# Token mixer: GpSimd multiplies half of the tokens of one product of the kernel generation, from the third group on

## Chip, cores and metric

One Trainium2 chip, one core. The metric is the device time of one execution in microseconds (us). Engines: PE is TensorE, DVE is VectorE, ACT is ScalarE, POOL is GpSimd, SP is SyncE.

## What is computed

A transformer block on x of 16 batches x 256 tokens x 64 states x 2. Its first stage makes the input of the other two: a diagonal state-space kernel, evaluated at 256 positions, which are the features of the attention behind it.

```python
dt = exp(log_dt); A = -exp(inv_A_real) + 1j * A_imag      # 256 tokens h, 64 states n
dA = (1 + A*dt/2) / (1 - A*dt/2)
V = exp(log(dA)[:, :, None] * arange(256))                # powers of dA
h = 2 * einsum('chn,hnl->chl', C * B, V).real             # 16 batches c, tokens h, features l
h = h + attention(layernorm(h))                           # 16 heads of 16, 4 key heads
h = h + ffn(layernorm(h))                                 # shared expert, routed ones by a condition
```

Only the einsum of the fourth line (generation) is touched by the change.

## The kernel before

**Generation.** The 256 tokens are worked through in 16 groups of 16, with two buffers (`half` 0 and 1) of four products each (`prod[half][0..3]`, 128 partitions x 16 tokens x 64). Every power of dA is split into an inner part (64 values, itself a product of 8 by 8) and an outer part (4 values, of which the first is 1).

Per group g:
- DVE (`group`, lines 1169 to 1188) waits until the matmuls of group g-2 are done (`gen_mm`, line 1172; they free the buffer). It then makes four products. Two of 128x896 elements (line 1179) multiply `high` by `low`, both in SBUF, into `prod[half][0]` and `[1]`. Two of 128x768 (line 1187) multiply the inputs `ca` and `cb` (in SBUF) by the outer powers `gain_ps` (in PSUM) into `prod[half][2]` and `[3]`. Each raises `multiplied`.
- GpSimd (`group`, lines 912 to 916) waits for the first two products (`multiplied` at 4g+2) and adds `prod[half][1]` to `prod[half][0]` in two halves of 8 tokens, 128x448 each, all in SBUF (line 916). Each raises `summed`.
- ScalarE fills in the columns of power 0 (`edges`, lines 706 to 708).
- PE (`group`, lines 390 to 395) waits for all four products (`multiplied` at 4g+4), the edges and, in two steps, for `summed`. It runs 32 matmuls (line 385) into `max_ps` or `exp_ps`.
- ScalarE copies the result to `h_feat` (line 756) in four pieces.

Ahead of the groups, DVE makes the powers for its own 128 tokens in each half of the partitions. ScalarE spreads them: `outer` (lines 711 to 715) copies the outer powers into `gain_ps` in four pieces for each half of the tokens, with the sign of the imaginary part turned for the upper partitions. In SBUF the outer powers exist only in `gain[:, :, first]`, spread over partitions otherwise than in `gain_ps`; its second half is unused.

Groups 0 and 1 stand written out on PE and DVE, the others in a loop of two groups a turn. GpSimd's loop held all 16 groups, ScalarE's the first 14.

**Order.** Every engine works its instructions in the order of the program; between engines there are only semaphores. GpSimd issues no DMA, SP none during the groups.

**After generation** comes the attention and feed-forward part, one batch a step, in an order written out by hand for every engine. The lines of it that the prediction speaks of are DVE's line 1362 (a subtraction, both operands in SBUF) and GpSimd's lines 965 to 996 (rotation, third part and bias of the queries).

Of the kernel before, what the change touches and what calls it, by code (L numbers as in the profile page):

```python
# [26 lines left out]
ALU = mybir.AluOpType  # L27
AX = mybir.AxisListType

P = 128  # L30
CH, SEQ, NS = 16, 256, 64
D = 256
TT = SEQ // P
A_N, B_N = 4, 64
# [19 lines left out]
GH = 8  # L54
GROUPS = P // GH
# [33 lines left out]
def vit_block_kernel(nc, xh, log_dt, pole, wqkv, bqkv, wo, bo, ws1, ws2, w1, w2, wr,  # L89
                     cos_t, sin_t, ident_d, out):  # L90
    with ExitStack() as ctx:
        def sb(name, shape, dt=F32):
            return ctx.enter_context(nc.sbuf_tensor(name, shape, dt))

        def sem(name):
            return ctx.enter_context(nc.semaphore(name))
# [6 lines left out]
        arena = sb("arena", [P, 12032])  # L103
# [41 lines left out]
        HH = SEQ // 2  # L145
# [5 lines left out]
        high = family(8, 4096, arena)  # L151
        gain = arena[:, 8192:10240].rearrange("p (r h a) -> p r h a", r=2, a=A_N)

        par_sb = arena[:, 10240:10240 + 5 * HH].rearrange("p (k h) -> p k h", k=5)
        hall_flat = h_all[:].rearrange("p c t f -> p (c t f)")
        ca = hall_flat[:, 0:4096].rearrange("p (c h) -> p c h", c=CH)
        cb = hall_flat[:, 4096:8192].rearrange("p (c h) -> p c h", c=CH)
        prod = [[region[:, (4 * i + k) * GC:(4 * i + k + 1) * GC] for k in range(4)] for i in range(2)]
# [41 lines left out]
        gain_ps = rest_ps[:].rearrange("p b n -> p (b n)").rearrange("p (r h a) -> p r h a", r=2, a=A_N)  # L200
# [4 lines left out]
        ld_dt, ld_par, ld_c, ld_w, ld_id, ld_q = (sem(f"ld_{n}") for n in ("dt", "par", "c", "w", "id", "q"))  # L205
# [4 lines left out]
        chain = sem("chain")  # L210
        families = sem("families")
        spread = sem("spread")
        multiplied = sem("multiplied")
        summed = sem("summed")
        gen_mm, gen_ev, gen_far = sem("gen_mm"), sem("gen_ev"), sem("gen_far")
# [45 lines left out]
        def last_rows(k, t):  # L261

            banks = gen_ps[1][:].rearrange("p b (h m) -> p b h m", h=GH // 2)
            rows = banks[B_N * t:B_N * (t + 1), k, :, 64 * t:64 * t + 64].rearrange("p h (c k e) -> p h c k e", k=2, e=2)
            return rows, slice(P - GH + k * (GH // 2), P - GH + (k + 1) * (GH // 2))
# [109 lines left out]
        def _(pe):  # L375


            def generate(g, half, by_bank):
                r1, l1, l2 = (prod[half][k].rearrange("p (h m) -> p h m", h=GH) for k in (0, 2, 3))
                banks = gen_ps[half][:].rearrange("p b (h m) -> p (b h) m", h=GH // 2)  # L380
                for h in range(GH):
                    if h % (GH // 2) == 0:
                        pe.wait_ge(summed, 2 * g + 1 + h // (GH // 2))
                    for n, l in enumerate((l1, l2)):
                        last = pe.matmul(banks[:, h, :], r1[:, h, :], l[:, h, :], start=(n == 0), stop=(n == 1))  # L385
                    if by_bank and h == GH // 2 - 1:
                        last.then_inc(gen_mm, 1)
                last.then_inc(gen_mm, 1)

            def group(g, half, by_bank=False):  # L390
                pe.wait_ge(multiplied, 4 * g + 4)
                pe.wait_ge(edged, 3 * g + 3)
                if not (isinstance(g, int) and g < 2):
                    pe.wait_ge(gen_ev, 4 * g - 4)
                generate(g, half, by_bank)
# [31 lines left out]
            for g in range(2):  # L427
                group(g, g)
            with pe.Fori(1, GROUPS // 2 - 1) as i:
                for half in range(2):  # L430
                    group(2 * i + half, half)
            for half in range(2):
                group(GROUPS - 2 + half, half, by_bank=(half == 1))
# [238 lines left out]
            with if_routed(pe):  # L672
                with pe.Fori(0, NE) as e:
                    pe.wait_ge(ex_w, e * 32 + 32)
                    centered([misc[2][:, FF * k:FF * (k + 1)] for k in range(2)], w1_e).then_inc(ex_cm, 1)
                    with pe.Fori(0, CH) as c:
                        n = e * CH + c
# [15 lines left out]
        def _(act):  # L693
# [5 lines left out]
            lo, hi = slice(0, NS), slice(NS, P)  # L699
            first, second = slice(0, HH), slice(HH, SEQ)  # L700
# [43 lines left out]
            act.wait_ge(spread, 17)  # L744
            act.wait_ge(far_high, 32)
            act.wait_ge(prep_mm, 3)

            def group(g, half):
                act.wait_ge(gen_mm, g + 1)
                banks = gen_ps[half][:].rearrange("p b (h m) -> p (b h) m", h=GH // 2)  # L750
                span = slice(g * GH, (g + 1) * GH) if isinstance(g, int) else bass.ds(g * GH, GH)
                for t in range(TT):
                    rows = banks[B_N * t:B_N * (t + 1), :, 64 * t:64 * t + 64].rearrange("p h (c k e) -> p h c k e", k=2, e=2)
                    for e in range(2):
                        dst = h_feat[B_N * e:B_N * (e + 1), :, t, :, span]
                        act.copy(dst.rearrange("p c k h -> p h c k"), rows[:, :, :, :, e]).then_inc(gen_ev, 1)
# [6 lines left out]
            for k in range(2):  # L763
                act.wait_ge(gen_mm, GROUPS + k)
                rows, span = last_rows(k, 0)
# [128 lines left out]
        def _(pool):  # L894
# [15 lines left out]
            pool.memset(carrier[:], 0.0).then_inc(consts, 1)  # L910

            def group(g, half):
                pool.wait_ge(multiplied, 4 * g + 2)
                r1, r2 = (prod[half][k].rearrange("p (h n) -> p h n", h=2 * GH)[:, :, 8:64] for k in range(2))
                for part in (slice(0, GH), slice(GH, 2 * GH)):
                    pool.tensor_tensor(r1[:, part], r1[:, part], r2[:, part], ALU.add).then_inc(summed, 1)  # L916

            with pool.Fori(0, GROUPS // 2) as i:
                for half in range(2):
                    group(2 * i + half, half)  # L920
            pool.wait_ge(ld_w, 16 * 4)
# [125 lines left out]
        def _(dve):  # L1047
# [12 lines left out]
            first = slice(0, HH)  # L1060
# [108 lines left out]
            def group(g, half):  # L1169

                if not (isinstance(g, int) and g < 2):
                    dve.wait_ge(gen_mm, g - 1)
                hs = slice(g * 2 * GH, (g + 1) * 2 * GH) if isinstance(g, int) else bass.ds(g * 2 * GH, 2 * GH)
                n = 2 * GH
                for r in range(2):
                    shape = [P, n, 7, 8]
                    xs = high[:, 1:8, r, hs].rearrange("p (m o) h -> p h m o", o=1).to_broadcast(shape)
                    ys = low[:, r, hs, :].rearrange("p h (o m) -> p h o m", o=1).to_broadcast(shape)
                    dve.tensor_tensor(prod[half][r].rearrange("p (h i j) -> p h i j", h=n, i=8)[:, :, 1:8, :], xs, ys,  # L1179
                                      ALU.mult).then_inc(multiplied, 1)  # L1180
                if isinstance(g, int) and g == 0:
                    dve.wait_ge(spread, 12)
                for r, c in enumerate((ca, cb)):
                    shape = [P, n, CH, A_N - 1]
                    xs = c[:, :, hs].rearrange("p (c o) h -> p h c o", o=1).to_broadcast(shape)
                    ys = gain_ps[:, r, hs, 1:A_N].rearrange("p h (o m) -> p h o m", o=1).to_broadcast(shape)
                    dve.tensor_tensor(prod[half][2 + r].rearrange("p (h c a) -> p h c a", h=n, c=CH)[:, :, :, 1:A_N],  # L1187
                                      xs, ys, ALU.mult).then_inc(multiplied, 1)

            group(0, 0)  # L1190
            dve.wait_ge(far_low, 32)
            group(1, 1)
            dve.wait_ge(spread, 17)
            dve.wait_ge(far_high, 32)
            with dve.Fori(1, GROUPS // 2) as i:
                for half in range(2):
                    group(2 * i + half, half)
            dve.memset(ctx_ps[:], 0.0).then_inc(cleared, 1)
            for k in range(2):
                dve.wait_ge(gen_mm, GROUPS + k)  # L1200
                rows, span = last_rows(k, 1)
# [207 lines left out]
            with if_routed(dve):  # L1409
# [5 lines left out]
                with dve.Fori(0, NE) as e:  # L1415
                    with dve.Fori(0, CH) as c:
                        n = e * CH + c
# [3 lines left out]
                        for t in range(TT):  # L1421
                            h = h_all[:, bass.ds(c, 1), t, 0:D].rearrange("p c f -> p (c f)")
# [56 lines left out]
```

## Time and profile before

| | us |
|---|---|
| median of 3 runs | 503.33 |
| lowest and highest | 500.99, 504.86 |
| profiled execution, its time | 502.93 |
| profiled execution, its span | 501.1 |
| busy in the span: PE | 440.6 (88%) |
| DVE | 376.9 (75%) |
| ScalarE | 286.5 (57%) |
| GpSimd | 231.1 (46%) |

The span goes from the first to the last instruction; 1.8 us of the execution's time lie around it. Starts in the rows are counted from the start of the span. Generation's groups lie between 35 and 107 us.

### The profile page before, as it was taken

What the parts mean: (1) busy time and instruction counts of PE and PEld (TensorE: products, weight loads), DVE (VectorE), ACT (ScalarE), POOL (GpSimd) and SP (SyncE); (2) the same over time, 40 slices, a digit from 0 to 9 for tenths busy, and PEclk for the clock granted to TensorE, in tenths of its full rate; (3) what the DMA queues carried; (4) which work ended last, traced back from release to release, by engine and by line L of the source; (5) the groups of instructions that cost most, each with busy time, mean ns of one, the idle gap of its engine ahead of it and who ended that gap; (6) DMA issues with size and microseconds to landing.
All of it is one profiled execution on the core that took longest, in us unless ns stands there. A gap on an engine that the chain in (4) does not pass through costs nothing.

```text
span 501.1 us, 10135 instructions
## 1 busy us (share of the span) xinstructions
PE 440.6 (88%) x3563; PEld 312.5 (62%) x3563; DVE 376.9 (75%) x700; ACT 286.5 (57%) x443; POOL 231.1 (46%) x408
## 2 busy tenths in 40 slices
PE   0547988996867899999999999999999999989785
PEld 0347888874644576676666667676676666656454
DVE  6999999966755678787877878778787877866233
ACT  1188888861116556565655657656565665655541
POOL 6005555536823273736556474573746556412011
PEclk9859999999879899999999999999999999999999
DMA  7970000005403042231423314142240423310011
GB/s 211 232 165 2 0 0 0 1 0 71 88 2 80 20 104 45 82 78 48 101 60 89 65 58 101 40 108 52 74 97 28 101 60 89 67 58 22 24 43 42
DMA packets 33499, 32.70 MB, mean 65 GB/s; under 512 B 4720, under 2 KB 30768, under 8 KB 33200
## 3 DMA queue, kind: packets, MB, share of 16 engines
q1 hardware_dynamic: 33008, 31.81, 26.1%
q10 hardware_dynamic: 448, 0.33, 0.6%
q8 instruction: 26, 0.43, 0.4%
q14 instruction: 17, 0.14, 0.1%
HBM read 5.87 MB, written 8.39 MB: 28 GB/s over the span
## 4 chain that ended last, share of the span: by engine, by line
PE 65%; DVE 19%; issue 5%; ACT 4%; DMA 3%; SPq 2%; DVEq 1%; POOL 0%; POOLq 0%
PE max_ps L472 12%; PE rest_ps L503 12%; PE exp_ps L486 11%; PE rest_ps L524 7%; PE rest_ps L556 6%; DVE region L1187 5%; DVE region L1179 4%; PE rest_ps L454 3%; PE rest_ps L565 3%; PE rest_ps L570 3%; DVE neg_max L1234 3%; PE rest_ps L547 2%; DMA k_stack<-arena 2%; PE rest_ps L530 1%; SPq L309 1%
## 5 line engine op out<-in xcount | busy, mean ns | idle before, releaser
L1234 DVE TENSOR_REDUCE neg_max<-max_ps 128x4 f32<-128x1024 f32 x124 | 150.9, 1217 | 46.9 <-PE max_ps L472 46.8
L799 ACT ACTIVATE arena<-exp_ps 128x1024 f32<-128x1024 f32 x128 | 131.3, 1026 | 86.4 <-PE exp_ps L486 86.3
L472 PE MATMUL max_ps<-k_stack,region 96*128 96x256 bf16 x496 | 76.6, 277 | 7.9 <-DVE neg_max L1234 6.7
L486 PE MATMUL exp_ps<-region,k_stack 99*128 99x256 bf16 x512 | 77.5, 273 | 1.5 <-ACT arena L799 0.8
L503 PE MATMUL rest_ps<-arena,tokens 128*17 128x256 f32 x1024 | 68.6, 386 | 2.3 <-ACT arena L799 2.3
L472 PEld LDWEIGHTS max_ps<-k_stack,region 96*128 96x128 bf16 x496 | 43.3, 98 | 37.7 <-DVE neg_max L1234 24.1
L916 POOL TENSOR_TENSOR region<-region 128x448 f32<-128x448 f32 x32 | 35.8, 1141 | 56.1 <-DVE region L1179 56.1
L486 PEld LDWEIGHTS exp_ps<-region,k_stack 99*128 99x128 bf16 x512 | 47.9, 97 | 17.9 <-issue 4.7
L983 POOL TENSOR_TENSOR arena<-arena 128x512 bf16<-128x512 f32 x15 | 17.3, 1155 | 68.4 <-ACT arena L827 68.4
L524 PE MATMUL rest_ps<-wqkv_sb,h_feat 128*128 128x392 f32 x128 | 48.3, 505 | 0.2 <-DVE tokens L1270 0.2
L503 PEld LDWEIGHTS rest_ps<-arena,tokens 128*17 128x17 f32 x1024 | 23.7, 97 | 29.0 <-issue 15.2
L1179 DVE TENSOR_TENSOR region<-arena 128x896 f32 (+1 forms) x32 | 38.1, 1230 | 2.2 <-issue 1.8
L940 POOL TENSOR_TENSOR var_eps<-mean_var,eps_tile 128x2 f32<-128x2 f32 x16 | 3.1, 197 | 77.3 <-DVE mean_var L1223 77.3
L965 POOL TENSOR_TENSOR arena<-tokens,cos_sb 128x320 f32<-128x320 f32 x30 | 24.4, 813 | 24.0 <-DVE tokens L1270 19.4
L556 PE MATMUL rest_ps<-wo_sb,arena 128*128 128x264 f32 x128 | 35.2, 399 | 0.2 <-ACT arena L780 0.2
L385 PE MATMUL max_ps<-region 128*128 128x128 f32 x256 | 30.6, 278 | 4.9 <-DVE region L1187 4.2
L807 ACT COPY arena<-rest_ps 128x512 f32<-128x512 f32 x32 | 18.8, 586 | 27.9 <-PE rest_ps L503 27.9
L385 PE MATMUL exp_ps<-region 128*128 128x128 f32 x256 | 30.7, 278 | 3.2 <-DVE region L1187 3.2
L385 PEld LDWEIGHTS max_ps<-region 128*128 128x128 f32 x256 | 29.2, 192 | 6.4 <-issue 5.1
L385 PEld LDWEIGHTS exp_ps<-region 128*128 128x128 f32 x256 | 29.2, 192 | 4.7 <-issue 3.6
L524 PEld LDWEIGHTS rest_ps<-wqkv_sb,h_feat 128*128 128x128 f32 x128 | 22.6, 194 | 11.3 <-issue 0.6
L1187 DVE TENSOR_TENSOR region<-h_all,rest_ps 128x768 f32 (+1 forms) x32 | 28.9, 942 | 0.1
(179 smaller groups left out, 741.0 us busy)
## 6 DMA issues: line engine op xcount, KB each, us to landing
region<-arena SPq DMA_DIRECT2D x94, 128.0 KB, 3.4
x_keep<-arena SPq DMA_DIRECT2D x16, 256.0 KB, 2.3
out<-h_all SPq DMA_DIRECT2D x16, 256.0 KB, 2.1
k_stack<-arena SPq DMA_DIRECT2D x94, 32.0 KB, 3.0
h_all<-in_xh SPq DMA_DIRECT2D x1, 2048.0 KB, 13.2
h_all<-in_xh SPq DMA_DIRECT2D x2, 1024.0 KB, 19.8
arena<-region SPq DMA_DIRECT2D x2, 512.0 KB, 7.1
arena<-h_feat SPq DMA_DIRECT2D x1, 448.0 KB, 4.2
```

The source lines that it names most:

```text
L385: last = pe.matmul(banks[:, h, :], r1[:, h, :], l[:, h, :], start=(n == 0), stop=(n == 1))
L472: last = pe.matmul(dst[:, i, SEQ * t:SEQ * (t + 1)], q_stack[b % STACKS][0:STACK, n, P * t:P * (t + 1)], k_stack[b % STACKS][0:STACK, j, : ...
L486: last = pe.matmul(exp_ps[:, i, SEQ * t:SEQ * (t + 1)], k_stack[b % STACKS][0:KROWS, j, P * t:P * (t + 1)], q_stack[b % STACKS][0:KROWS, n ...
L503: last = pe.matmul(ctx_ps[COL * j:COL * j + VW, SEQ * (g % 2):SEQ * (g % 2 + 1)], tokens[:, b % TOKENS, t, QK_HEADS + j, :], probs[g % 2][ ...
L524: last = pe.matmul(dst[:, 0:QKV + NE], h_feat[:, b, t, k, :], wqkv_sb[:, k, :], start=(k == 0), stop=(k == 1))
L556: last = pe.matmul(dst[:, 0:DL], ctx_t[:, k, P * t:P * (t + 1)], wo_sb[:, k, :], start=(k == 0), stop=(k == 1))
L799: act.activation(probs[g % 2][:, 2 * half:2 * half + 2, :], exp_ps[:], ACT.Exp, scale=SCALE) \
L916: pool.tensor_tensor(r1[:, part], r1[:, part], r2[:, part], ALU.add).then_inc(summed, 1)
L965: pool.tensor_tensor(rc, heads, table(cos_sb, 0, HD), ALU.mult).then_inc(rope_m, 1)
L1179: dve.tensor_tensor(prod[half][r].rearrange("p (h i j) -> p h i j", h=n, i=8)[:, :, 1:8, :], xs, ys, ALU.mult).then_inc(multiplied, 1)
L1187: dve.tensor_tensor(prod[half][2 + r].rearrange("p (h c a) -> p h c a", h=n, c=CH)[:, :, :, 1:A_N], xs, ys, ALU.mult).then_inc(multiplied, 1)
L1234: dve.tensor_reduce(neg_max[b % 2][:, :, :, g, c].rearrange("p t i -> p i t"), src[:].rearrange("p i (t k) -> p i t k", t=TT), AX.X, ALU.m ...
```

## The change

From group 2 on, DVE's fourth product (`cb` by the outer powers) covers only the first 8 tokens of the group. GpSimd makes the other 8, ahead of its two additions, into the same `prod[half][3]`. It reads the outer powers from `near_gain`, a copy in the unused second half of `gain` in SBUF (128 partitions x 128 tokens x 4) that ScalarE writes in four pieces ahead of its groups. PE waits for the new product too.

```diff
+        near_gain = arena[:, 8192:10240].rearrange("p (r h a) -> p r h a", r=2, a=A_N)[:, 1, HH:SEQ, :]
...
+        near_spread, near_l = sem("near_spread"), sem("near_l")
...
             def group(g, half, by_bank=False):
                 pe.wait_ge(multiplied, 4 * g + 4)
+                if not (isinstance(g, int) and g < 2):
+                    pe.wait_ge(near_l, g - 1)
...
             act.wait_ge(prep_mm, 3)
+            for own, part in ((lo, slice(0, HH // 2)), (hi, slice(HH // 2, HH))):
+                mine = gain[own, 1, first, :].rearrange("p (g h) a -> p g h a", h=2 * GH)[:, :, GH:2 * GH, 1:A_N]
+                for rows, sign in ((lo, 1.0), (hi, -1.0)):
+                    to = near_gain[rows, part, 1:A_N].rearrange("p (g h) a -> p g h a", h=GH)
+                    act.mul(to, mine, sign).then_inc(near_spread, 1)
...
             def group(g, half):
+                if not isinstance(g, int):
+                    pool.wait_ge(gen_mm, g - 1)
+                    shape = [P, GH, CH, A_N - 1]
+                    xs = cb[:, :, bass.ds(g * 2 * GH + GH, GH)].rearrange("p (c o) h -> p h c o", o=1).to_broadcast(shape)
+                    ys = near_gain[:, bass.ds(g * GH, GH), 1:A_N].rearrange("p h (o m) -> p h o m", o=1).to_broadcast(shape)
+                    pool.tensor_tensor(prod[half][3].rearrange("p (h c a) -> p h c a", h=2 * GH, c=CH)[:, GH:, :, 1:A_N],
+                                       xs, ys, ALU.mult).then_inc(near_l, 1)
                 pool.wait_ge(multiplied, 4 * g + 2)
...
-            with pool.Fori(0, GROUPS // 2) as i:
+            for g in range(2):
+                group(g, g)
+            pool.wait_ge(ld_c, 16 * 3)
+            pool.wait_ge(near_spread, 4)
+            with pool.Fori(1, GROUPS // 2) as i:
...
-                for r, c in enumerate((ca, cb)):
-                    shape = [P, n, CH, A_N - 1]
-                    xs = c[:, :, hs].rearrange("p (c o) h -> p h c o", o=1).to_broadcast(shape)
-                    ys = gain_ps[:, r, hs, 1:A_N].rearrange("p h (o m) -> p h o m", o=1).to_broadcast(shape)
-                    dve.tensor_tensor(prod[half][2 + r].rearrange("p (h c a) -> p h c a", h=n, c=CH)[:, :, :, 1:A_N],
+                second = (1, cb, hs, n) if isinstance(g, int) else (1, cb, bass.ds(g * n, GH), GH)
+                for r, c, cols, m in ((0, ca, hs, n), second):
+                    shape = [P, m, CH, A_N - 1]
+                    xs = c[:, :, cols].rearrange("p (c o) h -> p h c o", o=1).to_broadcast(shape)
+                    ys = gain_ps[:, r, cols, 1:A_N].rearrange("p h (o m) -> p h o m", o=1).to_broadcast(shape)
+                    dve.tensor_tensor(prod[half][2 + r].rearrange("p (h c a) -> p h c a", h=n, c=CH)[:, 0:m, :, 1:A_N],
                                       xs, ys, ALU.mult).then_inc(multiplied, 1)
```

## Rows read from the trace of the kernel before

**Rows 1.** Windows of four groups: length, busy us (instructions), granted clock, DMA share, GB/s
```profile
core 0: us, PE busy (x) PEld busy (x) DVE busy (x) ACT busy (x) POOL busy (x), PEclk, DMA share, GB/s
...
56.27:60.53 4.26, 3.83 (x32) 3.65 (x32) 4.10 (x4) 3.73 (x8) 2.23 (x3) 1.00 0.00 0
60.53:64.80 4.27, 3.83 (x32) 3.65 (x32) 4.10 (x4) 3.74 (x8) 2.24 (x3) 1.00 0.00 0
```

**Rows 2.** Groups of lines, 52 to 99 us: busy us, mean ns | idle before
```profile
L1179 DVE TENSOR_TENSOR region<-arena 128x896 f32 x23 | 27.5, 1232 | 2.0 <-issue 1.8 <-PE max_ps L385 0.2
L916 POOL TENSOR_TENSOR region<-region 128x448 f32<-128x448 f32 x23 | 25.7, 1141 | 22.3 <-DVE region L1179 22.3
```

**Rows 3.** Timeline of one group and the next one's first product: start, us, what
```profile
59.83 1.13 POOL L916 TENSOR_TENSOR region<-region 128x448 f32<-128x448 f32 x1
...
60.53 1.37 DVE L1179 TENSOR_TENSOR region<-arena 128x896 f32 x1 [0.16 <-issue]
...
60.70 3.83 PE L385 MATMUL exp_ps<-region 128*128 128x128 f32 x32 [0.43 <-DVE region L1187]
...
61.83 1.08 DVE L1179 TENSOR_TENSOR region<-arena 128x896 f32 x1
...
62.83 0.94 DVE L1187 TENSOR_TENSOR region<-h_all,rest_ps 128x768 f32 x1
...
62.83 1.81 DVE L1187 TENSOR_TENSOR region<-h_all,rest_ps 128x768 f32 x2
...
62.99 2.24 POOL L916 TENSOR_TENSOR region<-region 128x448 f32<-128x448 f32 x2 [2.03 <-DVE region L1179]
...
63.70 0.94 DVE L1187 TENSOR_TENSOR region<-h_all,rest_ps 128x768 f32 x1
...
64.81 1.37 DVE L1179 TENSOR_TENSOR region<-arena 128x896 f32 x1 [0.17 <-issue]
...
64.96 3.83 PE L385 MATMUL max_ps<-region 128*128 128x128 f32 x32 [0.43 <-DVE region L1187]
```

**Rows 4.** Timeline at 119 us
```profile
119.03 0.70 DVE L1362 TENSOR_TENSOR arena<-arena 128x512 bf16<-128x512 f32 x1 [0.36 <-ACT arena L827]
...
119.26 1.07 POOL L974 TENSOR_TENSOR rope_sum<-arena 128x256 f32<-128x256 f32 x1
...
119.65 0.95 DVE L1362 TENSOR_TENSOR arena<-arena 64x256 bf16<-64x256 f32 x1
```

**Rows 5.** The instructions of line 974: ns min/median/max
```profile
L974 POOL TENSOR_TENSOR rope_sum<-arena x30: 732/737/1069, 119.3 to 428.0; 128x256 f32<-128x256 f32 x30
```

**Rows 6.** Groups of lines on GpSimd, shapes kept apart
```profile
L916 POOL TENSOR_TENSOR region<-region 128x448 f32<-128x448 f32 x32 | 35.8, 1141 | 56.1 <-DVE region L1179 56.1
...
L965 POOL TENSOR_TENSOR arena<-tokens,cos_sb 128x320 f32<-128x320 f32 x30 | 24.4, 813 | 24.0 <-DVE tokens L1270 19.4 <-PE rest_ps L535 4.4
...
L996 POOL TENSOR_TENSOR h_all<-h_all,bo_sb 128x512 f32<-128x512 f32 x16 | 20.2, 1270 | 0.0
```

**Rows 7.** Timeline about the start of the loop
```profile
40.52 0.48 ACT L714 COPY rest_ps<-arena 64x384 f32<-64x384 f32 x1
...
42.77 1.13 POOL L916 TENSOR_TENSOR region<-region 128x448 f32<-128x448 f32 x1
...
43.25 1.22 ACT L756 COPY h_feat<-max_ps 64x256 f32 x2 [1.83 <-PE max_ps L385]
...
45.74 0.30 ACT L706 COPY region<-arena 64x128 f32 x1
```

**Rows 8.** Windows with the granted clock: columns as in rows 1
```profile
22.40:36.10 13.70, 4.00 (x19) 4.01 (x20) 13.26 (x30) 9.61 (x13) 0.00 (x0) 0.50 0.83 172
36.10:43.40 7.30, 5.26 (x46) 4.86 (x44) 7.15 (x8) 5.32 (x12) 3.97 (x4) 1.00 0.09 19
122.00:123.00 1.00, 0.04 (x1) 0.00 (x0) 0.00 (x0) 0.00 (x0) 0.92 (x3) 1.00 1.21 123
123.00:124.00 1.00, 0.24 (x2) 0.27 (x3) 0.00 (x0) 0.00 (x0) 0.92 (x4) 1.00 1.15 125
124.80:128.30 3.50, 2.77 (x12) 2.34 (x12) 1.14 (x4) 0.58 (x2) 3.50 (x4) 0.51 0.92 123
```

## Prediction

> **What bounds the kernel now.** I read three views in this order: the table of windows over four groups of the generation loop, the groups of lines in it, and then the timeline of single instructions in one group, which decides. The change touches only this loop (36 to 107 us of the span) and four copies ahead of it; the attention part behind it, 394 us, is the same code and only starts earlier or later.
>
> The windows show a steady period: 4.26 or 4.27 us for each group of 16 tokens, with PE busy 3.83 of it, DVE 4.10, ScalarE some 3.7 and GpSimd 2.24 [rows 1]. Read by shares, DVE is the bound (96%) and GpSimd is half idle, waiting for DVE's line 1179 [rows 2]. The timeline of single instructions says something else [rows 3]. In the steady group at 60.5 us, call the four DVE products M1, M2 (line 1179, both operands in SBUF) and L1, L2 (line 1187, one operand in PSUM), and GpSimd's two additions A1, A2 (line 916, both operands in SBUF).
> - A2 of the group before runs from 59.83 to 60.96. M1 starts at 60.53 by the record, while A2 still runs, and takes 1.37 us; M2, the same instruction alone, takes 1.08. M1 ends at 61.90, 0.94 after the end of A2. The same pair overlaps in this way in each of the 14 groups from 43 us on; [rows 3] has the next one too (M1 at 64.81, again 1.37), and the groups of lines have the mean over M1 and M2 in that stretch [rows 2], 1.23, half way between 1.08 and some 1.38.
> - M2 ends at 62.91. A1 starts at 62.99, A2 ends at 65.23. L1 and L2 (62.83 to 64.64) run beside A1 and A2 at their full speed: 0.94 each, never longer.
>
> So M1 isn't slow: it stands still until A2 has finished. A GpSimd addition and a DVE product with both operands in SBUF exclude each other, and the period is the closed circle of the four instructions that exclude each other: 0.94 (M1 behind A2) + 1.01 (M2) + 0.08 (to A1) + 2.24 (A1, A2) = 4.27 us, which is the period. L1 and L2 lie beside A1 and A2: they end at 64.64, 0.59 before A2. PE comes right behind (its next group starts 0.32 after L2 ends) and has 0.43 us of slack in each period.
>
> The exclusion works in the other direction too, at 119 us [rows 4]: the DVE product of line 1362 (both operands in SBUF) runs from 119.03 to 119.73, GpSimd's line 974 starts at 119.26 and takes 1.07 us where its median is 0.737 [rows 5]. It ends at 120.33, 0.60 after the DVE product: it stood still as well, and only the first 0.14 us of it (0.74 less 0.60) was spent meanwhile. The second DVE product was issued at 119.65, before that end, and ends only at 120.60: who asked first had the turn.
>
> The Trainium skill says the same of this pair ("SBUF — State Buffer", Who interferes with whom): a VectorE instruction with two SBUF inputs contends with a GpSimd instruction that reads SBUF, and the second to issue is blocked until the first is done; one with a single SBUF input isn't. Both the 1.37 us of M1 and the untouched 0.94 us of L1 agree. This rule speaks against the change. By it the sum is the one below; without it, the gain of the first rival.
>
> **The change part by part.**
> (a) *L2 shrinks* from 768 to 384 elements in the 14 groups from 2 on. From 1.08 us at 896 elements and 0.94 at 768 the slope is 1.1 ns an element, so L2 takes about 0.52 and DVE has 0.42 us less work, 5.9 us over 14 groups. But L1 and L2 lie under A1 and A2, outside the circle. The gain inside the loop is 0. It comes back once: the last group's matmuls start behind L2. L2 would end 1.31 after M2 in place of 1.73, still behind A1 (1.22): **-0.4 us, once**. If that cover were gone the full 5.9 would count, which is the first rival.
>
> (b) *GpSimd gets a product X* of 128x384, both operands in SBUF (that is what the copy is for), ahead of A1 and A2, 14 times. No GpSimd product of this shape is in the trace. The nearest rows [rows 6]: 320 elements 0.81 us, 448 elements 1.14, 512 elements 1.27. Between the first two 384 gives **0.98 us**. From below I keep the 320 row, 0.81; from above the 512 row, 1.27. Its innermost runs are three elements, shorter than in any GpSimd row; on DVE the runs of three in line 1187 and of eight in line 1179 cost the same per element, so I take no extra, but that is a rival.
>
> (c) *Where X stands.* It reads SBUF, so it joins the circle. It waits for the matmuls of group g-2, as M1 does; these end long before (next point), so X is issued as soon as A2 of the group before is done. By then M1 has been waiting. By the turn-taking of rows 4 the order is A2, M1, X, M2, A1, A2. X behind M1 costs 0.98 - 0.14 = 0.84; M2 then no longer follows M1 but stands behind X, 0.94 in place of 1.01. Added per group: 0.84 - 0.07 = **0.77 us**. If X comes ahead of M1 the addition is its spacing, 0.98 - 0.04 = 0.94; if M2 keeps its turn and X comes behind it, A1 follows X without the 0.08 handover: 0.84 + 2.19 against 2.32, or 0.71. So 0.71 to 0.94 whatever the order, and 14 groups make 10.8 us (9.9 to 13.2). A price of X of 0.81 takes 2.4 off, one of 1.27 adds 4.1.
>
> (d) *Who waits for that.* The new period is 4.27 + 0.77 = 5.04 us. PE needs 3.83 of it and starts some 0.3 us behind L2 or A1 of its group, so it ends 4.1 us behind that, inside the period: the matmuls of group g-2 are done some 2 us before M1 of group g has its turn (one period and A2, 6.1 us, behind A1 of group g-2), and neither that wait nor X's is ever last. PE's new wait for X costs 0: X stands ahead of A1 on GpSimd and PE waits for A1 anyway. ScalarE (3.7 us a group) follows PE.
>
> (e) *The four copies on ScalarE* (64 partitions x 192 elements). Lines 706 and 714 take 0.30 us for 128 and 0.48 for 384 elements, so 0.34 each, 1.4 together. ScalarE sits idle 1.83 us at just that place, before its first eviction at 43.25 [rows 7]: **0**. At 0.48 each they would take 1.9, a tenth of a microsecond too long, once. The first X can't start before A2 of group 1 ends at 43.90, by when they are done. Groups 0 and 1, now written ahead of GpSimd's loop, are the same instructions. The register work for X's addresses falls while X waits its turn: 0. No DMA is added, removed or moved.
>
> **Sum:** +10.8 - 0.4 = +10.4 us. On the profiled execution (502.93) 513.3; on the median of the runs (503.33) 513.7. I say 513.5 us.
>
> **Rivals.**
> 1. *X runs beside M1 and the shorter L2 counts* (faster). If X didn't hold up M1 and M2, and A2 neither, DVE would need about 3.6 us a group and PE would be the bound: 3.83 plus some 0.12 from group to group, 3.95. 14 x 0.32 = 4.5 us less: 498.4. For it: GpSimd's 2.03 us of idle time per group [rows 3] and DVE's 96%. Against it: M1 in every steady group ends 0.94 behind A2, and X is one more instruction of the same kind. The gain would need that exclusion gone for X and for A2 together. 0.05.
> 2. *X is hidden*: it overlaps with M1 and M2 (the other way round from A2 and M1), the circle stays 4.27, 503. For it: line 974 is the only clear case of GpSimd standing still. Against it: that case. 0.06.
> 3. *X is dear*: the runs of three elements make it cost well over 1.27 us. At twice my price, 1.96, it adds 14 x 0.98 = 13.7 more: 527. Against it: the GpSimd rows lie on one line whatever their strides. 0.12.
> 4. *PE's clock falls* in the loop, since PE is busy 3.83 of 5.04 (76%) in place of 90%. At the lower level a group's matmuls take 7.7 us and the period goes to 7.8, so a spell of 14 us at that level, as at 22 us, costs some 5 us: 518.5 (14 us hold 1.8 groups in place of 2.8). Against it: from 36 to 43.4 us PE was busy 5.26 of 7.30 (72%) and kept 1.00; the fall at 124.8 came after two microseconds with 0.04 and 0.24 busy [rows 8]. 0.04.
>
> That the change doesn't do what it says isn't open: the added product must appear. The forecast has the remaining 0.73.
>
> **How the numbers follow.** The forecast's own range, over the order of turns and the price of X, is 510 to 518 (510.0 with the cheapest X and the cheapest order, 517.4 with the dearest X; both dearest together, 519.8). Measurements of this kernel tell about 1% (5 us) from no change. Rival 1 gives 498.4, 1% below: 0.04 of its 0.05 go to faster, 0.01 to no change. Rival 2 gives no change, and so does 0.02 of the forecast's chance (all terms small and the scatter of the runs): 0.09 in all. Slower by over 1% (above 508.4) is the rest: 0.87. The range for 8 in 10 goes from 507 to 521: up to an X of 1.5 us, half of rival 3, and down past the forecast's cheapest case by the scatter of the runs. It leaves out 0.17: rivals 1 and 2 and the dear half of 3.
>
> **What would show it.** In the changed profile: the period of the loop 5.0 us (steps c, d); a GpSimd product of 0.98 us alone or up to 2 us by the record, standing behind M1; M1 or M2 longer than 1.08 by about the time of X; L2 at 0.52 with DVE idle behind it, and PE's idle time per group up from 0.43 to 1.2 us. The shift of the first attention instruction should equal the whole change. The forecast is wrong if the period falls or stays at 4.27 with X in it, if X itself takes over 1.3 us while DVE isn't in its way, or if the granted clock drops in the loop.

## The result, and the profile after

| | us |
|---|---|
| after, 4 executions | 510.07 (509.80 to 510.37) |
| before, 4 executions beside them | 502.85 (500.99 to 504.86) |
| ratio | 1.0143, 95% interval 1.0102 to 1.0184 |
| the same pair again, after (6 executions) | 512.39 (511.07 to 515.16) |
| before (17) | 502.16 (498.84 to 504.02) |
| ratio | 1.0206, 95% interval 1.0177 to 1.0235 |

The change makes the kernel slower, by 7.2 us in the first set and by 10.2 in the second. The forecast was 513.5: a sum of +10.4, which gave 513.3 on the profiled execution and 513.7 on the median.

The loop first. The windows of three groups after the change, columns as in [rows 1]:

```profile
52.63:57.54 4.91, 3.83 (x32) 3.65 (x32) 4.91 (x5) 3.83 (x8) 3.88 (x4) 1.00 0.00 0
57.54:62.44 4.90, 3.83 (x32) 3.65 (x32) 4.90 (x5) 3.62 (x8) 3.87 (x4) 1.00 0.00 0
62.44:67.35 4.91, 3.83 (x32) 3.65 (x32) 4.91 (x5) 3.84 (x8) 3.88 (x4) 1.00 0.00 0
```

The period has gone from 4.27 to 4.91 us. DVE has less to compute and is busy 4.91 in place of 4.10: the record counts an instruction that stands still as busy. The timeline of the group at 62.4 us, which answers to [rows 3] (line 1199 is M1 and M2, 1208 L1 and L2, 932 the additions, 927 the new product X):

```profile
61.27 2.23 POOL L932 TENSOR_TENSOR region<-region 128x448 f32<-128x448 f32 x2 [1.03 <-DVE region L1199]
62.44 2.00 DVE L1199 TENSOR_TENSOR region<-arena 128x896 f32 x1
62.84 3.83 PE L387 MATMUL exp_ps<-region 128*128 128x128 f32 x32 [0.97 <-ACT h_feat L765]
63.46 1.69 POOL L927 TENSOR_TENSOR region<-h_all,arena 128x384 f32 x1
64.37 1.73 DVE L1199 TENSOR_TENSOR region<-arena 128x896 f32 x1
66.18 2.23 POOL L932 TENSOR_TENSOR region<-region 128x448 f32<-128x448 f32 x2 [1.03 <-DVE region L1199]
66.89 0.54 DVE L1208 TENSOR_TENSOR region<-h_all,rest_ps 128x384 f32 x1
```

The ends tell the order. A2 ends at 63.50, M1 at 64.44 (0.94 behind it), X at 65.15 (0.71 behind M1), M2 at 66.10 (0.95 behind X), A1 starts at 66.18 and A2 ends at 68.41. The circle is 0.94 + 0.71 + 0.95 + 0.08 + 2.23 = 4.91 us: A2, M1, X, M2, A1, the turns of the forecast. M1 and M2, unchanged instructions, now read 2.00 and 1.73 us. L2 takes 0.54 and gains nothing. PE's idle time is mostly 0.97 to 1.2 us a group in place of 0.43.

How much of that reaches the end? The last two of DVE's copies of generated values, in the timeline, before and then after:

```profile
106.98 0.93 DVE L1204 COPY h_feat<-exp_ps 64x128 f32<-64x128 f32 x2 [0.87 <-PE exp_ps L385]
```
```profile
115.50 0.92 DVE L1225 COPY h_feat<-exp_ps 64x128 f32<-64x128 f32 x2 [0.87 <-PE exp_ps L387]
```

Generation ends 8.5 us later. That is 14 x 0.64 = 9.0 from the period, less 0.4 for the shorter L2 of the last group (e1_short below shows this 0.4 alone). The span grew by 6.7 only (501.1 to 507.8). The missing 1.8 us lie in the first batches of the attention part. Windows over the same 322 matmuls, before and after:

```profile
150.00:192.00 42.00, 37.31 (x322) 23.26 (x322) 27.36 (x48) 25.07 (x35) 19.80 (x38) 0.96 0.25 62
```
```profile
158.50:198.60 40.10, 35.40 (x322) 22.58 (x321) 27.02 (x48) 24.71 (x35) 19.66 (x38) 1.00 0.26 65
```

Before, TensorE's granted clock was 0.50 (1.2 in place of 2.4 GHz) for 3.4 us at 165.8 us, a spell in which PE was busy throughout:

```profile
165.80:169.20 3.40, 3.40 (x23) 1.34 (x24) 1.23 (x1) 0.57 (x2) 0.63 (x2) 0.50 0.00 0
```

After it was 1.00 here. The second experiment below asks whether the change did that.

### The profile page after: what moved, and what is told of

Its sections match the earlier page's. It is cut to its first block, busy times and chain, and to the rows that moved or that the text cites. A ratio compares the mean times of both kernels' runs of the same rounds, so it can differ in the third digit from the quotient of the medians.

```text
span 507.8 us, 10211 instructions
## 1 busy us (share of the span) xinstructions
PE 438.3 (86%) x3563; PEld 311.5 (61%) x3563; DVE 387.2 (76%) x700; ACT 287.6 (57%) x447; POOL 253.5 (50%) x422
## 4 chain that ended last, share of the span: by engine, by line
PE 64%; DVE 18%; issue 7%; ACT 4%; DMA 3%; SPq 2%; DVEq 1%; POOL 0%; POOLq 0%
PE max_ps L476 12%; PE rest_ps L507 11%; PE exp_ps L490 10%; PE rest_ps L528 7%; PE rest_ps L560 6%; DVE region L1199 6%; PE rest_ps L458 3%; PE rest_ps L569 3%; DVE region L1208 3%; PE rest_ps L574 3%; DVE neg_max L1255 3%; PE rest_ps L551 2%; DMA k_stack<-arena 2%; PE rest_ps L534 1%; SPq L311 1%
## 5 line engine op out<-in xcount | busy, mean ns | idle before, releaser
L490 PEld LDWEIGHTS exp_ps<-region,k_stack 99*128 99x128 bf16 x512 | 47.8, 97 | 17.4 <-issue 3.8
L1199 DVE TENSOR_TENSOR region<-arena 128x896 f32 (+1 forms) x32 | 55.1, 1761 | 0.2
L1267 DVE TENSOR_TENSOR h_all<-rest_ps,h_all 128x264 f32<-128x264 f32 x32 | 13.8, 432 | 19.6 <-PE rest_ps L560 18.1
```

The source lines that it names most:

```text
L490: last = pe.matmul(exp_ps[:, i, SEQ * t:SEQ * (t + 1)], k_stack[b % STACKS][0:KROWS, j, P * t:P * (t + 1)], q_stack[b % STACKS][0:KROWS, n ...
```

## The experiments

The theory: an instruction that reads SBUF on GpSimd and one with two SBUF operands on DVE take turns, and the loop's period is the sum of these turns. The rivals: the loop is bound by DVE's work; or X costs time because it stands ahead of the additions in GpSimd's order; or X costs time only because GpSimd's idle time was too short for it.

**e1_short: the shorter L2 alone.** GpSimd's `group` loses X, PE its wait:

```diff
-                if not isinstance(g, int):
-                    pool.wait_ge(gen_mm, g - 1)
...
-                                       xs, ys, ALU.mult).then_inc(near_l, 1)
                 pool.wait_ge(multiplied, 4 * g + 2)
```

> The changed kernel without GpSimd's product: DVE's fourth product keeps its 384 elements from group 2 on, and nobody makes the other half (8 of 16 tokens of it are left out and stale values are multiplied). If the period is the circle of the four instructions that exclude each other, the shorter product lies under the two additions and gives nothing: period 4.27 us, M1 still 1.37, total 0.4 us below the kernel before. If the loop is bound by DVE's work (4.10 of 4.27 busy), the period falls to what PE needs, 3.95, and the total by 4.5 us.

Measured: 502.06 against 501.53, ratio 1.0019 [0.9990, 1.0048]; period 4.27. From its timeline:

```profile
75.76 2.24 POOL L923 TENSOR_TENSOR region<-region 128x448 f32<-128x448 f32 x2 [2.03 <-DVE region L1190]
77.17 2.78 DVE L1190 TENSOR_TENSOR region<-arena 128x896 f32 x2 [0.16 <-issue]
```

M1 is issued 0.4 us sooner and stands still 0.4 us longer: M1 and M2 take 2.78 together where [rows 3] has 1.37 and 1.08 with an overlap. L2 takes 0.54 in place of 0.94. This took 14 x 0.40 = 5.6 us of work from the engine with the highest busy share in the loop, and the loop is no faster: only the end of generation comes 0.46 us sooner (107.45 in place of 107.91), the shorter L2 of the last group. DVE's work is not the bound.

**e8_again: the changed kernel unaltered**, more executions.

> The changed kernel once more, unaltered, in five rounds beside the kernel before. Its generation ends 8.5 us later in the profile, but its total was 7.2 us above before. In the profiled executions the difference is 1.6 us of TensorE clock: the one of before has a spell of 3.4 us at 0.50 at 162 us, the one of after has none. If such spells come by chance in both kernels, more rounds give a ratio near 1.017 (8.5 us). If the change itself moves the attention part past a spell, the ratio stays at 1.014 and no execution of the changed kernel has it.

Measured: the ratio 1.0206 of the table, above the 1.017 of the first case. Its own profile has the spell again, and generation ends at the same time as in the first profile (115.55 + 0.92). Its windows over the spells:

```profile
149.50:159.70 10.20, 8.41 (x31) 4.85 (x31) 5.32 (x9) 1.02 (x3) 2.13 (x3) 0.52 0.01 3
176.80:180.20 3.40, 3.40 (x25) 2.02 (x18) 1.07 (x2) 1.61 (x2) 0.00 (x0) 0.56 0.00 0
```

So the changed kernel has executions with this spell and without, but 1.0206 [1.0177, 1.0235] lies above the 1.017 that chance alone was expected to give. The three profiles hold the same 3563 matmuls, so the shift of one and the same matmul can be followed. At the end of generation it is 8.5 us in both profiles of the changed kernel. At 161 us of before (the one with `ident_b`) it is 8.2 in the first and 9.9 in the second; from 170 us to the end it stays at 6.7 and 9.9. A late matmul, before, after and in e8_again:

```profile
498.11 0.19 PE L670 MATMUL rest_ps<-any_gate 128*1 128x1 f32 x2 [1.79 <-DVE any_gate L1406]
504.78 0.19 PE L674 MATMUL rest_ps<-any_gate 128*1 128x1 f32 x2 [1.79 <-DVE any_gate L1427]
508.01 0.19 PE L674 MATMUL rest_ps<-any_gate 128*1 128x1 f32 x2 [1.79 <-DVE any_gate L1427]
```

The shift changes only around the spells of half clock, which between generation and 500 us all lie before 180 us of the span. So in these profiles the change costs 8.5 us, and the clock, set against that of before, takes 1.8 off in one and adds 1.4 in the other. For the executions without a profile this isn't shown: at nearly the same mean clock (0.974 to 0.977) they took 509.8 to 510.4 us in the first set and 511.1 to 511.8 in the second. What sets where a spell falls, and what the rest is, stays open.

**e3_memset: X replaced by writes that read next to nothing.**

```diff
+                    own = prod[half][3].rearrange("p (h c a) -> p h c a", h=2 * GH, c=CH)
+                    pool.tensor_tensor(own[:, GH:GH + 1, 0, 1:A_N], near_gain[:, 0:1, 1:A_N], near_gain[:, 0:1, 1:A_N], ALU.mult)
+                    pool.memset(own[:, GH + 1:GH + 5, :, 1:A_N], 0.0)
+                    pool.memset(own[:, GH + 5:, :, 1:A_N], 0.0).then_inc(near_l, 1)
```

> The changed kernel with GpSimd's product replaced by writes that read nothing: one product of 3 elements, which carries the wait, and two memsets of 192 and 144 elements, about 1 us in all (half of the fourth product is left out: constants in its place). If SBUF reads of the product are what holds up M1 and M2, the period is 4.27 us and M1 and M2 together take what they took before (1.37 and 1.08): total 0.4 us below before. If the reason is that GpSimd's additions start later because another instruction of this length stands ahead of them, the period stays at 4.9 and the total near 510.

Measured: 503.24 (one execution). The ends of M1 lie 4.26 or 4.27 us apart, so the period is that of before.

```profile
73.02 2.75 DVE L1198 TENSOR_TENSOR region<-arena 128x896 f32 x2 [0.19 <-issue]
73.78 1.04 POOL L925 TENSOR_TENSOR region<-arena 128x3 f32<-128x3 f32 x1
74.76 0.26 POOL L926 MEMSET region<- 128x192 f32 x1
74.95 0.22 POOL L927 MEMSET region<- 128x144 f32 x1
75.85 2.23 POOL L931 TENSOR_TENSOR region<-region 128x448 f32<-128x448 f32 x2 [0.67 <-DVE region L1198]
```

A product of three elements takes 1.04 us: it reads, so it waits out M1. The memsets run beside M2 at their own speed, and M1 and M2 end as in e1_short (2.75). The memsets were shorter than I had estimated, 0.26 and 0.22 us, but GpSimd is still taken up from 73.78 to 75.17, and A1 starts 0.08 behind M2 as ever. Standing ahead of the additions costs nothing; the reads do. The rival of order falls.

**e4_twice: X made twice**, first into a spare buffer.

```diff
+                    into = spares[half][:].rearrange("p (h c a) -> p h c a", h=2 * GH, c=CH)[:, GH:, :, 1:A_N]
+                    pool.tensor_tensor(into, xs, ys, ALU.mult).then_inc(near_l, 1)
```

> The changed kernel with GpSimd's product made twice, the first time into a spare buffer. By the circle a second turn is added: behind X both M2 and the second X want the port. With M2 first 0.95 + 0.70 + 0.95 + 0.70 + 2.19 = 5.5 us, in the other case 5.7; against the kernel before +17 to +20 us. If the product's cost was only what did not fit into GpSimd's idle time, which is still 1.03 us a group, the second one of 0.84 is absorbed: 4.9 and 510 us.

Measured: 519.27 (one execution, before 501.53). Generation ends 17.4 us later than before; with the 0.4 of the shorter L2 that is 1.27 a group, a period of 5.54 on the mean. GpSimd's 1.03 us of idle time didn't absorb a product of 0.84: the rival of idle time falls. That the mean meets the 5.5 of the expectation is in part luck, as the turns it was added up from don't occur. The ends of M1 lie 4.4 to 7.9 us apart, the turns fall in another order from group to group, and a group's matmuls sometimes wait for an addition 2.4 us:

```profile
68.44 0.83 POOL L930 TENSOR_TENSOR region<-h_all,arena 128x384 f32 x1
69.24 3.07 POOL L935 TENSOR_TENSOR region<-region 128x448 f32<-128x448 f32 x2
70.06 3.21 DVE L1202 TENSOR_TENSOR region<-arena 128x896 f32 x2 [2.06 <-PE exp_ps L388]
```

Where X doesn't stand still it takes 0.83 us, not the 0.98 of the forecast. Behind such waits of PE the granted clock also falls twice inside the loop, and the two longest periods (7.9) are the ones with a fall. The first:

```profile
78.20:81.60 3.40, 3.40 (x19) 3.40 (x18) 0.84 (x2) 0.17 (x1) 3.40 (x5) 0.50 0.00 0
```

**e5_no_reads: the additions of the kernel before replaced by memsets.**

```diff
-                    pool.tensor_tensor(r1[:, part], r1[:, part], r2[:, part], ALU.add).then_inc(summed, 1)
+                    if part.start == 0:
+                        pool.tensor_tensor(tiny[:, half], tiny[:, half], tiny[:, half], ALU.add).then_inc(tick, 1)
+                    pool.memset(r1[:, part], 0.0).then_inc(wiped, 1)
+                    pool.memset(r2[:, part], 0.0).then_inc(summed, 1)
```

> The kernel before with GpSimd's two additions replaced by memsets of the same buffers, 448 elements each, two for one addition, about as long together (the sum of the first two products is left out, zeros are in its place). Nothing on GpSimd reads SBUF but one addition of 2 elements. If reads of the additions hold up M1, M1 falls from 1.37 to 1.08 us, and the period to PE's floor, 3.95 us: some 4.5 us below before. If M1 is long for another reason, 4.27 stays.

Measured: 500.00 against 501.53, ratio 0.9968 [0.9934, 1.0002]. One of its 10 executions took 2400.6 us, for a reason that isn't known, and the ratio leaves it out.

```profile
76.39 2.09 DVE L1186 TENSOR_TENSOR region<-arena 128x896 f32 x2 [0.62 <-PE max_ps L387]
78.40 1.81 DVE L1194 TENSOR_TENSOR region<-h_all,rest_ps 128x768 f32 x2
...
80.20 1.09 DVE L1186 TENSOR_TENSOR region<-arena 128x896 f32 x1
```

M1 takes 1.09: its length came from the additions' reads. But the period falls only to 4.13 on the mean (3.82 and 4.43 in turn), not to 3.95: every other group, M1 waits for PE to free its buffer. Generation ends 2.5 us earlier, not 4.5. Over two groups the chain is now 0.27 (from PE's end to M1) + 3.82 (DVE's four products) + 0.33 (to PE) + 3.83 (PE) = 8.25 us. So removing the turns, with L2 at its full length, is worth 0.14 us a group. L2 stands in this chain: with the 0.40 shorter L2 as well it would be 7.85, 3.93 a group. That is an estimate from these rows; no run has both.

**e6_behind: X behind the additions.**

```diff
+                for part in (slice(0, GH), slice(GH, 2 * GH)):
+                    pool.tensor_tensor(r1[:, part], r1[:, part], r2[:, part], ALU.add).then_inc(summed, 1)
                 if not isinstance(g, int):
                     pool.wait_ge(gen_mm, g - 1)
```

> The changed kernel with GpSimd's product behind its two additions in place of ahead of them. By the circle M1 now waits for A2 and X, and X has no handover of its own: 0.95 + 1.00 + 0.08 + 2.23 + 0.80 = 5.06 us in place of 4.91; PE starts behind X: 14 x 0.80 + 1.3 = 12.5 us above before in the generation. If only the place ahead of the additions cost time (they start later), the period goes back to 4.27.

Measured: 524.12 (one execution), generation ends 22.4 us later than before. Neither number held. I had X follow A2 at once; but M1 of the next group already waits by then, so the turns are A2, M1, X, M2 as in the change, and PE, which needs X for the group before, starts behind M1 of the next one:

```profile
64.75 2.10 DVE L1199 TENSOR_TENSOR region<-arena 128x896 f32 x2 [2.15 <-PE max_ps L387]
...
69.12 1.69 POOL L931 TENSOR_TENSOR region<-h_all,arena 128x384 f32 x1
71.13 5.46 PE L387 MATMUL max_ps<-region 128*128 128x128 f32 x32 [2.48 <-POOL region L931]
```

PE is idle 2.5 us, DVE waits for it, and the clock falls in the loop, again and again from 72.5 us on. Until then the ends of M1 lay 4.26 and some 6.2 us apart in turn, 5.2 on the mean, near the 5.06 expected; the later ones are up to 9.2. The 32 matmuls at 71 us take 5.46 us; the window, columns as in [rows 1]:

```profile
73.00:76.00 3.00, 3.00 (x17) 3.00 (x16) 0.09 (x1) 0.00 (x0) 1.88 (x2) 0.52 0.00 0
```

This is rival 4 of the prediction, as in e4_twice, in a kernel in which PE is idle longer than in the changed one, whose loop kept 1.00.

**e7_dve_adds: more work for the busiest engine.** DVE adds the first 4 tokens right behind M2, GpSimd the other 12:

```diff
+                dve.wait_ge(multiplied, 5 * g + 2)
+                r1, r2 = (prod[half][k].rearrange("p (h n) -> p h n", h=n)[:, 0:4, 8:64] for k in range(2))
+                dve.tensor_tensor(r1, r1, r2, ALU.add).then_inc(multiplied, 1)
...
-                for part in (slice(0, GH), slice(GH, 2 * GH)):
+                for part in (slice(4, GH), slice(GH, 2 * GH)):
```

> The kernel before with the additions of the first 4 of 16 tokens on DVE, right behind M2, and 12 left on GpSimd. DVE adds at 1.0 ns an element and GpSimd at 2.5, so the circle gets shorter although DVE, the busiest engine, gets more work: 0.95 + 1.00 + 0.07 + 0.38 + 0.08 + 1.74 = 4.22 us in place of 4.27, 0.7 us less in all. If DVE's work were the bound (4.10 busy of 4.27), it would go up by 0.38 a group, 6 us.

Measured: 502.47 against 502.16, ratio 1.0016 [0.9995, 1.0037]; M1 reads 1.09, and the periods are 4.22 and 4.46 in turn, 4.33 on the mean. The 6 us of the rival didn't come: 0.39 us of added DVE work a group cost 0.07. But the 0.7 us of gain didn't come either: the short periods are now DVE's own chain, the long ones its wait for PE, as in e5_no_reads. (The profile is of an execution of 508.2 us, in which generation begins 2.8 us later than before, behind 17.1 us at half clock in place of the 13.7 of [rows 8]. In the loop the clock was 1.00.)

**Why X took 0.84 and not 0.98.** Three kernels price single GpSimd instructions behind the last step, each waited for; the e9 one has DVE beside it.

```diff
+            for n, op in ((384, ALU.mult), (384, ALU.mult), (384, ALU.add), (448, ALU.mult), (448, ALU.add),
+                          (320, ALU.mult), (320, ALU.add), (512, ALU.mult), (512, ALU.add)):
+                pool.tensor_tensor(spares[0][:, 0:n], source[:, 0:n], source[:, 0:n], op).then_inc(priced, 1)
```

> The kernel before with six GpSimd products of 384 elements added behind its last step, each waited for: as in the change; both operands broadcast but the result without gaps; only the second operand broadcast; only the first; none, in runs of three; none, contiguous. The forecast took 0.98 us for all of them; the changed kernel shows 0.84. If broadcasting makes a product cheap, the first two take 0.84 and the last two about 1.0. If the size of the trace's larger rows misled (fixed cost too small in the fit), all six take 0.84. If runs of three cost anything, the last is the cheapest.

> The kernel before with nine GpSimd instructions behind the end of all other work, each waited for: products and additions of 384, 448, 320 and 512 elements, contiguous, while DVE has nothing to do. In the run before this one six products of 384 elements took 0.83 to 0.87 us whatever their pattern (two held up by DVE aside), where the line through the additions of the kernel gives 0.98 to 1.0. If a product is cheaper than an addition, the product of 448 takes about 0.95 and the addition of 384 about 1.0. If 448 is dear for its length alone, product and addition cost the same at each length, 0.83 at 384 and 1.1 at 448.

> The kernel before with nine GpSimd additions of 448 elements behind the end of all other work: contiguous with one operand read twice, with operands 1024, 2048 and 448 elements apart; in runs of 56 the same way (once, 1024 and 2048 apart), runs into a contiguous result, and in place. The loop's additions take 1.14 us, in place or not; a contiguous one that reads one operand twice took 0.93. If two different operands cost the 0.21, the second, third and fourth take 1.14 already; if runs do, the fifth does and those don't.

e9_prices: 0.83 to 0.87 for four of six, among them both operands broadcast (0.87), only the second (0.85), and none, with one operand read twice. (Broadcast means that elements are read repeatedly.) The first read 1.03 beside a DVE instruction with two SBUF operands; the fourth, with only the first operand broadcast, 1.04, and whether DVE held it up is open. Runs of three against none cost 0.03 (0.86 and 0.83). e10_operations, groups of lines (product and addition are the same at every length, 1.67 ns an element and 0.18 us; each reads one operand twice):

```profile
L1051 POOL TENSOR_TENSOR spare<-h_feat 128x384 f32<-128x384 f32 x3 | 2.5, 825 | 3.9 <-DVE routed_n L1418 3.8
L1051 POOL TENSOR_TENSOR spare<-h_feat 128x512 f32<-128x512 f32 x2 | 2.1, 1038 | 0.2
L1051 POOL TENSOR_TENSOR spare<-h_feat 128x448 f32<-128x448 f32 x2 | 1.9, 932 | 0.2
L1051 POOL TENSOR_TENSOR spare<-h_feat 128x320 f32<-128x320 f32 x2 | 1.4, 718 | 0.2
```

Both my causes, operation and length, fell. e13_operands, timeline: contiguous with one operand read twice, then with two different ones, then the same two cases in runs of 56:

```profile
496.84 0.93 POOL L1057 TENSOR_TENSOR spare<-h_feat 128x448 f32<-128x448 f32 x1 [3.78 <-DVE routed_n L1424]
...
497.85 1.12 POOL L1057 TENSOR_TENSOR spare<-h_feat 128x448 f32<-128x448 f32 x1
...
501.45 0.93 POOL L1057 TENSOR_TENSOR spare<-h_feat 128x448 f32<-128x448 f32 x1
...
502.46 1.12 POOL L1057 TENSOR_TENSOR spare<-h_feat 128x448 f32<-128x448 f32 x1
```

Reading 448 different elements through each operand costs 1.12 us, reading the same ones twice 0.93. Runs of 56, distance and writing in place change nothing. The additions of the loop read different elements; X, whose operands both repeat elements, was priced from them and costs what reading one operand twice does. The products of e9_prices with X's patterns bear this out (0.87 and 0.85 where 384 different elements in each operand would take some 0.99, an estimate at 2.1 ns an element and 0.18 us). No run changed X's broadcasting alone, so for X itself it is argued, not shown.

**e11_apart and e12_apart_change: the additions' results in a buffer of their own**, without and with the change, tried before e13_operands had told that writing in place is free:

```diff
-                    pool.tensor_tensor(r1[:, part], r1[:, part], r2[:, part], ALU.add).then_inc(summed, 1)
+                    pool.tensor_tensor(to[:, part], r1[:, part], r2[:, part], ALU.add).then_inc(summed, 1)
```

> The kernel before, with GpSimd's additions writing to a buffer of their own in place of the first operand. Behind the end of all work a contiguous instruction of 448 elements with its result apart took 0.93 us, product or addition; the additions of the loop take 1.14, in place and in runs of 56. If writing in place costs the difference, the additions fall to 0.93, the circle to 3.85, and the period to what the loop without GpSimd reads had, 4.13 on the mean: 2 us below before. If the runs cost it, 1.14 and 4.27 stay and the total is that of before.

> The same alteration in the changed kernel. If writing in place is what costs 0.21 us an addition, the circle with GpSimd's product is 4.91 - 0.42 = 4.49 us, still above the 4.13 of the kernel without it: 5 us above it. If the runs cost it, 4.91 stays.

Measured: ratio 0.9993 [0.9969, 1.0018] and period 4.27; with the change 511.1 (before 502.2) and 4.91. The second case in both. None of the versions that compute the whole result is measurably faster than the kernel before.

## Why the prediction was right, and where it was off

- *What bounds the loop*: the circle of turns. It held: 4.91 us is the sum of the turns after as 4.27 was before, e1_short shows the hidden L2, e3_memset that the reads matter and not the place.
- *(a) L2 gains nothing but 0.4 us once*: it took 0.54 (forecast 0.52), generation's 8.5 us is 9.0 less 0.4, and e1_short ends 0.46 sooner.
- *(b) The price of X*: the step that was off. 0.98 was forecast, 0.84 measured. The 0.14 in each of 14 groups makes 2.0 us, all of the distance from +10.4 to the 8.5 us at the end of generation. The rows of 448 and 512 elements read more different elements than X does, and that of 320 (line 965) repeats its second operand. So they don't lie on one line, as rival 3 has it: from 320 to 448 the slope is 2.6 ns an element, from there to 512 it is 2.0. That 0.84 stayed above the lower bound of 0.81 is luck.
- *(c) The order of turns* A2, M1, X, M2, A1 held to the letter, from a single earlier event at 119 us: 0.94, 0.71, 0.95.
- *(d)* PE's matmuls of 62.84 end at 66.67, the M1 that needs them has its turn at 68.41: 1.7 us of room, 2 forecast. Its clock stayed at 1.00 in the loop.
- *(e)* ScalarE's four copies took 1.52 us in its idle 1.83 (1.4 forecast) and moved nothing: its first eviction is at 43.24, before at 43.25 [rows 7].
- *Rivals*: X wasn't hidden and wasn't dear. I had priced the first one, and e5_no_reads with it, by PE's work alone, without the coupling of PE and DVE through the two buffers. For e5_no_reads that was wrong: 4.13 and not 3.95. For the rival itself, with its shorter L2, the same chain gives 3.93, so its 3.95 was near, but no run shows it.
- *The attention part behind generation, put at nothing*: the forecast was that its first instruction would shift by the whole change. It shifted by 8.5 us, and the totals rose by 7.2 and 10.2. The 511.4 that 502.9 + 8.5 would give lies between 510.07 and 512.39. In the profiles, spells of TensorE's half clock account for the distance (1.8 us less, 1.4 us more); between the two sets a part of it, and the cause of the spells, stayed open.

## What to carry to other kernels

Before moving work to an idle engine, list which resource each instruction holds, not which engine: here GpSimd idled half the time because it was not its turn, and an instruction put into that gap lengthened the loop by its whole turn. Add up the ends, not the busy times: an instruction whose record overlaps another engine's and whose end keeps a fixed distance (0.94 us) from that one's end is waiting, and a busy share of 96% may hold 0.3 us of standing still. And look for what comes next before pricing a gain: with L2 at its full length the next bound lay 0.14 us a group below this one.

## What the hardware showed that was not expected

- A GpSimd product or addition costs less when its two operands are the same elements (e13_operands: 0.93 against 1.12 us at 448 elements). With the same elements the slope is 1.67 ns an element (e10_operations); with different ones it is 2.1, if the fixed 0.18 us is the same. The Trainium skill ("GPSIMD Engine Reference", Instruction dispatch) has the two inputs share one read port, with a floor of about 2.5 cycles an element for two inputs; at the 1.2 GHz that the same page names this is an estimate of 2.08 ns. Different operands agree with it, and the same operand read twice undercuts it.
- A GpSimd read of three elements stands still behind a DVE product as a long one does (e3_memset: 1.04 us; an addition of two elements alone takes 0.20), while memsets beside DVE's M2 run on (0.26 and 0.22).
- Spells of half clock come and go between executions of one kernel in the same stage: the one at 165.8 us before is missing in the first profile of the changed kernel, is there in the second, and is worth 1.6 us.
